# TensorE's program of a window-attention stage: which strips stand in a hardware loop and which are written out

## What was changed

PE's program leaves the shared loop helper and numbers the strips through all images. Strip 0 is written out, strips 1 to 11 are a loop, strip 12 is written out. Then, for each following image, one loop of 13 passes takes strip 13 of the image before and strips 0 to 11 of this one, and strip 12 is written out. Strip 55 ends the stage. PE has six strips written out instead of twelve, four loops as before, and 50 passes through them instead of 44. The order of PE's instructions and its waits are the same; the other engines' programs are untouched.

```diff
-            def step(G, i, s, gg, near):
+            def step(G, gg, near, norms):
                 ng = 1 - gg
-                norms = at_norms(i, s) and gg == 0
...
-                if norms:
-                    group_means(i + 1, norms_at(i), 6)
-                    group_variances(i + 1, norms_at(i), 6)
+                if norms is not None:
+                    group_means(*norms, 6)
+                    group_variances(*norms, 6)
...
+            def strip(S, norms=None):
+                for gg in range(2):
+                    def near(k, g=S * 2 + gg if isinstance(S, int) else None):
+                        return g is None or 0 <= g + k < NG
+                    step(S * 2 + gg, gg, near, norms if gg == 0 else None)
+
             group_means(0, ((0, 0),), 6)
             group_variances(0, ((0, 0),), 6)
-            group_loop(pe, step, prologue, epilogue)
+            prologue()
+            strip(0)
+            with pe.Fori(1, GN_STRIP) as s:
+                strip(s)
+            strip(GN_STRIP, (1, norms_at(0)))
+            for i in range(1, NIMG):
+                with pe.Fori(i * STRIPS - 1, i * STRIPS + GN_STRIP) as s:
+                    strip(s)
+                strip(i * STRIPS + GN_STRIP, (i + 1, norms_at(i)))
+            strip(NIMG * STRIPS - 1)
+            epilogue()
```

## The program it belongs to

```python
x = x + window_attention(group_norm(x))     # x: (4, 128, 112, 112) float32, windows of 8x8, 8 heads
x = x + linear_attention_block(group_norm(x))   # ReLU linear attention, 3x3 depthwise conv, MLP of 1024
return x
...
win = windows(x)                             # window_attention, T = 64 tokens a window
xn = layer_norm(win) * ln_gamma + ln_beta
q, k, v = split(xn @ w_qkv.T + b_qkv)
attn = softmax((q / sqrt(16)) @ k.T)         # each head
return (attn @ v) @ w_out.T + b_out
```

## Where the time went without the edit

| | |
|---|---|
| median of three runs | 2586.67 us (2583.75 to 2592.45) |
| the profiled execution's own time | 2589.18 us |
| its span | 2587.4 us |
| granted TensorE clock, mean | 0.989 |
| PE busy | 2443.7 us (94%) |
| DVE busy | 2154.8 us (83%) |
| ACT busy | 2136.7 us (83%) |
| POOL busy | 1833.4 us (71%) |
| chain that ended last, whole span | PE 84%, ACT 6%, DVE 6%, issue 3% |
| queue q8, kind "instruction" | 119 packets, 1.95 MB |

### One profiled run, no edit

How to read it: one execution, slowest core, us unless ns; L and a number is a source line. 1 busy time by engine, 2 the same in 40 slices (tenths; PEclk the granted TensorE clock), 3 DMA queues, 4 the chain that set the end, 5 groups by cost and what they waited for, 6 DMA issues and landing times.

```text
span 2587.4 us, 111806 instructions
## 1 busy us (share of the span) xinstructions
PE 2443.7 (94%) x45884; PEld 2110.6 (82%) x45884; DVE 2154.8 (83%) x4424; ACT 2136.7 (83%) x3757; POOL 1833.4 (71%) x1826
## 2 busy tenths in 40 slices
PE   3999789989998999899899999999999999999999
PEld 2777567766776777798799999999999999999998
DVE  5899789978997888667788888888888888888885
ACT  2778678767776787566599999999999999999998
POOL 2555455545555555566488888888888888888888
PEclk9999999999999999999899999999999999999999
DMA  4222122212221111344201111111111111100000
GB/s 148 80 83 81 46 94 78 78 61 94 78 78 47 58 50 51 106 131 123 85 29 43 37 38 43 40 43 37 38 44 40 43 37 38 43 26 22 21 18 25
DMA packets 55800, 152.28 MB, mean 59 GB/s; under 512 B 6608, under 2 KB 20944, under 8 KB 55632
## 3 DMA queue, kind: packets, MB, share of 16 engines
q1 hardware_dynamic: 55632, 149.93, 17.7%
HBM read 98.52 MB, written 51.38 MB: 58 GB/s over the span
## 4 chain that ended last, share of the span: by engine, by line
PE 84%; ACT 6%; DVE 6%; issue 3%; POOL 0%; DMA 0%; SPq 0%; DVEq 0%; POOLq 0%; ACTq 0%
PE bank L1321 11%; PE bank L1323 10%; PE bank L1322 10%; PE quad_banks L1321 8%; PE quad_banks L1322 8%; PE quad_banks L1323 8%; PE bank L1389 5%; PE quad_banks L1378 4%; PE bank L1404 3%; PE quad_banks L1482 3%; PE bank L1340 3%; PE bank L1482 3%; ACT prob L682 2%; PE bank L1310 2%; DVE vx L990 2%
## 5 line engine op out<-in xcount | busy, mean ns | idle before, releaser
L618 POOL TENSOR_TENSOR hl<-hf,hh 128x448 fp32r<-128x448 f32 x896 | 1025.8, 1158 | 168.2 <-ACT hf L817 154.9
L1197 DVE SCALAR_TENSOR_TENSOR bank<-oring,dw,bank 128x448 f32<-128x448 f32 x896 | 615.0, 686 | 20.0
L816 ACT ACTIVATE hh<-quad_banks,fc1i 128x448 fp32r<-128x448 f32 x896 | 582.4, 650 | 54.7 <-PE quad_banks L1323 46.0
L817 ACT ACTIVATE hf<-quad_banks,fc1i 128x448 f32<-128x448 f32 x896 | 583.7, 652 | 0.0
L1321 PE MATMUL quad_banks<-t1h,w_hi 128*128 128x448 f32 x896 | 328.5, 367 | 5.6 <-DVE t1l L1216 5.6
L1322 PE MATMUL quad_banks<-t1h,w_lo 128*128 128x448 f32 x896 | 328.1, 366 | 0.0
L1323 PE MATMUL bank<-hl,w_hi 128*128 128x448 f32 x896 | 327.9, 366 | 0.0
L1323 PE MATMUL quad_banks<-t1l,w_hi 128*128 128x448 f32 x896 | 327.6, 366 | 0.0
L1322 PE MATMUL bank<-hh,w_lo 128*128 128x448 f32 x896 | 327.4, 365 | 0.0
L1321 PE MATMUL bank<-hh,w_hi 128*128 128x448 f32 x896 | 327.1, 365 | 0.0
L529 POOL TENSOR_TENSOR xn_lo<-xn,xn_hi 128x512 fp32r<-128x512 f32 x112 | 128.1, 1144 | 191.9 <-ACT xn_hi L660 191.9
(11 more groups left out here) (195 smaller groups left out, 6064.5 us busy)
## 6 DMA issues: line engine op xcount, KB each, us to landing
ximg<-x SPq DMA_DIRECT2D x112, 448.0 KB, 3.4
ximg<-x_in SPq DMA_DIRECT2D x56, 448.0 KB, 3.4
x<-ximg SPq DMA_DIRECT2D x56, 448.0 KB, 2.5
y_out<-yb SPq DMA_DIRECT2D x112, 224.0 KB, 2.0
xs<-x_in SPq DMA_DIRECT2D x42, 448.0 KB, 3.4
wm<-wm_in SPq DMA_DIRECT2D x1, 512.0 KB, 5.4
w1f<-w_in SPq DMA_DIRECT2D x1, 512.0 KB, 8.7
w<-w_in SPq DMA_DIRECT2D x1, 512.0 KB, 9.6
```

Source lines behind the costliest of these rows:

```text
L618: g.tensor_tensor(hl[:, k, :], hf[:, k, :], hh[:, k, :].bitcast(F32), ALU.subtract).then_inc(hl_ready, 1)
L816: a.activation(hh[:, j, :], p, ACT.Gelu, bias=bias)
L817: a.activation(hf[:, j, :], p, ACT.Gelu, bias=bias).then_inc(hf_ready, 1)
L1197: m = d.scalar_tensor_tensor(acc, src, dw[:, k:k + 1], acc, ALU.mult, ALU.add)
```

## Forecast, written ahead of the run

PE is nearly saturated inside the loops; passages between images lose about 54 us, mostly to DVE and ACT work in the chain. 2586.7 - 9 (new code) + 1 (loop turns) = 2579 us, 8 times in 10 between 2567 and 2589.

## Measured

Change in run time: -0.43%.

The change makes the kernel faster: 2574.11 us (median of six runs, 2572.67 to 2575.52) against 2584.98 us for the kernel before (six runs, 2580.68 to 2592.45). The ratio is 0.9957, with a 95% interval of 0.9947 to 0.9967; the medians differ by 10.9 us.

What follows compares the result with a forecast made beforehand.

Steps and rivals of the forecast that it cites:

- faster by over 0.3%: Outcome class for the whole kernel, given chance 0.50, against 0.41 for within 0.3% and 0.09 for slower by over 0.3%.
- Issue in the chain as the price of new code: First passage between images: issue 9.5 us against 5.2 at the loop's rate; excess about 4.3 us is PE awaiting new instructions.
- If two thirds go, that is 3 us a passage: Passages between images: strips 13 and 0 leave new code, a first pass stays; 3 us saved each, 9 us for three.
- The slack behind DVE's work swallows a little: Passages between images: slack behind DVE's work was expected to swallow a little of the 9 us saved.
- Six more turns, each with a piece of 0.64 us: I take 1 us: PE's loops: six added turns cost up to 3.8 us, nothing where PE waits for others; taken as 1 us.
- The rival in which the stall at strip 13 takes all back: First pass at strip 13 stalls as at strip 1, passage is DVE's, six turns paid fully: 2590 us; no separate chance.

## Looking back

### Why the prediction was right, and what was mis-sized

The main cause is that PE stalls on instructions it hasn't met before, and the change halves these at each passage between images. Per passage the instruction queue moved 20 packets of 16 KB before and 10 after (119 and 90 in the whole execution). With one further first pass of PE's loop added at strip 5, where everything else runs steadily, that strip grew from 16.83 to 19.86, 20.08 and 19.43 us, and the kernel took 2583.4 us. On that chip the kernel before took 2587.4 us, and the changed kernel, worked out from its ratio of 0.9957, would take 2576.2 us.

**The direction and the size of the whole.** The prediction said 2579 us, 7.7 us less; it was 2574.1 us, 10.9 us less than the kernel before in the same comparison. The time lay inside the range, and the bounds of faster by over 0.3% were met (0.43%).

**Issue in the chain as the price of new code.** The prediction read the excess of "issue" over the steady loop as PE waiting for new instructions. That was right. Of the chain's issue in the three passages 10.2 us left (4.0, 4.2 and 2.0), about what the time fell by. PE's own idle pieces of over 0.15 us put down to issue fell from 26.2 to 12.3 us in the window-attention stage. Each of the 161 such pieces in six traces ended 2.2 to 3.3 us after the start of an instruction packet, in written-out strips and in first passes alike, and none lay in a strip whose code PE had met in an earlier pass.

**"If two thirds go, that is 3 us a passage".** This term was too small. The excess over the loop's 5.6% was 4.3, 6.0 and 1.9 us in the three passages (10.3% of 92 us, 12.3% of 90 and 7.6% of 95, each less 5.6% of its stretch), 12.2 us in all, and 10.2 of it went: five sixths, not two thirds. The prediction had measured only the first passage and taken it for all three. That its 4.3 us stood so near the mean of the three, 4.1, was luck. It also counted the first pass as only moved, from strip 1 to strip 13. But strip 13 was new code in the kernel before too, written out, so nothing moved: a strip of new code vanished from strip 1. That strip fell from 21.4, 21.5 and 18.9 us to 17.3, 17.3 and 16.8, while strip 13 rose by only 1.8 us over three passages.

**"The slack behind DVE's work swallows a little".** This held for strip 0, which also lost its four or five packets. Putting strips 13 and 0 into a loop, with the first pass at strip 1 left as it was, was worth 2.8 us for three passages (0.8 to 6.0; ratio 0.9987, 0.9977 to 0.9997), against some 8 us for strip 1 alone. In the two profiled executions the three strips 0 lost 4.7 us of idle pieces put down to issue and became 3.4 us shorter. The three steady strips given one first pass each gained 7.0 us of pieces and became 8.9 us longer. So in these executions a stall in strip 0 cost less than one in a steady strip. Without a single packet strip 0 still took 19.0, 19.0 and 18.5 us, 1.6 to 2.2 above a steady strip, so something other than the fetch held it. That it was a wait for DVE under which the stalls hid is argued and not shown.

**"Six more turns, each with a piece of 0.64 us: I take 1 us".** The term is nothing. The 0.64 us of the chain isn't PE's turn: it stands between two copies on DVE in the middle of a strip, as these pieces of the chain in the kernel before show.

```profile
373.95 1.11 PE bank L1340 x32
375.06 0.02 issue
375.08 0.06 DVE vx L990
375.14 0.64 issue
375.78 0.71 DVE vx L990
```

On PE itself the first matmul after a turn waited 0.31 us for ACT's exponential, and the first matmul of the written-out strip 12 waited the same 0.31 us for the same thing. Steady strips took 16.83 us in both kernels. Of PE's instructions in order of time in the kernel after, this is the first of strip 12, which is written out:

```profile
258.43 0.43 PE L1358 MATMUL quad_banks<-k,q 32*64 32x128 bf16 x32 [0.31 <-ACT prob L682]
```

**The rival in which the stall at strip 13 takes all back** did not come about: strip 13 took 61.1 us over three passages before and 62.9 after, and strip 1 fell from 61.8 to 51.5.

The Trainium skill, in "Runtime: NRT & Kernel Launch", section "Instruction fetch mechanics", says that the instruction memories are refilled in 16 KiB blocks while the engine runs, that PE's holds 128 KiB, and that crossing a block is one DMA tail-bump, "mostly hidden". The packet size agrees, and so does the absence of packets in steady loops, whose pass fits in five packets. That the crossing is mostly hidden does not hold for PE here: five packets cost a steady strip 3 us, 0.6 us each, and the measurement decides.

**What stays open.** No run put a written-out strip into the steady part. But the kernel before has strips 13 and 0 written out one behind the other, in the second passage with no loop's end or entry for 62 us, and their pieces stand behind packets just as those of first passes do, so entering a loop isn't the cause. Why a packet's piece is sometimes 1.2 us and sometimes under 0.3 isn't shown. How much the data traffic adds to it isn't settled: with the loads for the next image's statistics cut from 448 to 64 KB the kernel before took 2581.1 us and the kernel after 2573.4.

### What to carry to other kernels

Count the packets of the instruction queue by stretch before asking what an unrolled passage costs: where an engine is saturated and short instructions follow close on each other, each 16 KB of code met for the first time cost about 0.6 us on PE, and code in a loop's later passes nothing that could be measured (the loop's body is some 80 KB; a larger one wasn't tried). Make loops run across boundaries that differ only in numbers, and keep written out only the step that truly differs; if a step has to be new code, a place where the engine waits for another anyway is the cheapest (2.8 us for three strips 0, with 0.8 to 6.0 as its interval, against 7 to 10 us for three strips 1 or 5). A piece of "issue" in the chain is PE's fetch only if it cuts a run of PE's own matmuls: look at the engine's instructions in order of time before pricing it.

### What the hardware showed that was not expected

- A loop of PE whose pass has some 630 matmuls and as many weight loads turned without a measurable cost and without fetching again (0 packets from 350 to 500 us), though its first pass took four to five packets of 16 KB.
- The other instruction queue, q14, hardly changed (49 packets before, 49 after); splitting a loop of PE alone moved q8 from 90 to 104 packets. So q8 is PE's.
- Cutting the loads of the next image's strips from 448 to 64 KB made the kernel before 6.3 us faster, although the 16 DMA engines were busy only 20% of the first passage. They come in bursts: in the strip from 332 to 354 us the DMA engines' share for data was 36.4%, against 24.8% in a steady strip of the kernel after. By what way they hold PE up isn't shown.
- In the last image the steady strips took 16.90 us instead of 16.83 in both traces of PE's program as it was before, and 16.83 in all four of the others, about 0.7 us in all; the cause wasn't looked for.
